# Four-layer graph network on one core: first MLP product as two column halves, full-height low products, window bases in groups of eight, two sum tables in layer 1

**Profiler page.** One profiled execution on the slowest core, in us unless ns is written; L12 is line 12 of the kernel. 1 busy time (PEld: TensorE's weight loads), 2 busy tenths in 40 slices (PEclk: granted clock), 3 DMA queues, 4 the chain that ended last, 5 costly groups with the idle time before them and its releaser, 6 DMA issues. The chain is left out here.

```text
span 5281.8 us, 90715 instructions
## 1 busy us (share of the span) xinstructions
PE 4550.9 (86%) x21470; PEld 3141.7 (59%) x21470; DVE 4164.8 (79%) x9453; ACT 2211.6 (42%) x4712; POOL 2462.5 (47%) x2660
## 2 busy tenths in 40 slices
PE   2788876779999999999999999999999577777776
PEld 0232242357777777777777777777777466666665
DVE  6999945349999999999999999999995454445444
ACT  1777730025555555555555555555552100000000
POOL 1000000025555555555555555555552477777774
PEclk9999978869999999999999999999997555555555
DMA  2211115357777777777877777777782343443332
GB/s 55 88 82 73 73 49 228 134 118 172 176 177 174 174 177 175 172 175 176 177 172 175 176 176 174 175 175 175 174 175 57 75 99 96 98 99 98 96 97 63
DMA packets 560270, 719.35 MB, mean 136 GB/s; under 512 B 201126, under 2 KB 309478, under 8 KB 556262
## 3 DMA queue, kind: packets, MB, share of 16 engines
q1 hardware_dynamic: 501670, 634.62, 47.9%
q0 software_dynamic: 52288, 81.11, 8.5%
q10 hardware_dynamic: 6208, 2.47, 0.2%
HBM read 663.54 MB, written 54.36 MB: 136 GB/s over the span
## 5 line engine op out<-in xcount | busy, mean ns | idle before, releaser
L1309 POOL DMA_INDIRECT attn_rows<-x_twice,attn_idx x808 | 992.4, 1228 | 237.9 <-issue 175.6
L1659 POOL DMA_INDIRECT msg_rows<-a_rows,msg_idx x808 | 826.3, 1023 | 369.0 <-issue 217.1
L1252 ACT CAST attn_z_hi<-attn_z 128x512 fp32r<-128x512 f32 x1010 | 621.4, 620 | 253.2 <-DVE attn_z L1501 247.2
L1501 DVE TENSOR_TENSOR attn_z<-attn_xt,attn_sh 128x512 f32<-128x512 f32 x1010 | 679.1, 689 | 27.5 <-ACT attn_xt L1242 6.5
L1328 POOL TENSOR_TENSOR acc_den<-acc_den,attn_sums 128x256 f32 x808 | 583.8, 722 | 188.8 <-POOL acc_den L1328 151.9
L1697 PE MATMUL msg_at_dst<-msg_bwin,msg_pick 128*128 128x64 f32 x1616 | 397.5, 428 | 318.1 <-DVE msg_pick L1723 290.4
L1697 PEld LDWEIGHTS msg_at_dst<-msg_bwin,msg_pick 128*128 128x128 f32 x1616 | 359.7, 327 | 398.4 <-DVE msg_pick L1723 343.6
L1507 DVE TENSOR_TENSOR attn_z_lo<-attn_z,attn_z_hi 128x512 fp32r<-128x512 f32 x808 | 551.7, 683 | 1.2 <-ACT attn_z_hi L1252 0.8
L1330 POOL MEMSET acc_den<- 128x6656 f32 x1 | 5.6, 5645 | 1057.2 <-POOLq L90 1057.2
L1637 ACT ACTIVATE msg_msg<-msg_pre 128x256 f32<-128x256 f32 x202 | 84.1, 417 | 988.6 <-DVE msg_pre L1738 988.6
L1738 DVE TENSOR_TENSOR msg_pre<-msg_rows,msg_at_dst 128x256 f32<-128x256 f32 x202 | 85.1, 421 | 471.1 <-DMA msg_rows<-a_rows,msg_idx 471.1
(11 more groups left out here) (285 smaller groups left out, 10797.8 us busy)
## 6 DMA issues: line engine op xcount, KB each, us to landing
attn_sh<-in_edge_sh SPq DMA_DIRECT2D x404, 640.0 KB
attn_dst<-dst_scaled SPq DMA_DIRECT2D x202, 256.0 KB
attn_qwin<-q_rows SPq DMA_DIRECT2D x808, 64.0 KB
attn_mask<-dst_step SPq DMA_DIRECT2D x202, 256.0 KB, 3.5
msg_dst<-dst_scaled SPq DMA_DIRECT2D x202, 256.0 KB, 3.2
counts<-chunk SPq DMA_DIRECT2D x15, 3100.0 KB, 9.4
chunk_late<-counts SPq DMA_DIRECT2D x15, 3100.0 KB, 10.6
attn_feat<-in_edge_feat SPq DMA_DIRECT2D x202, 128.0 KB
```

Source lines behind the costliest of these rows:

```text
L1252: nc.scalar.copy(z_hi[p][:, c, :], z[:, c % 2, :]).then_inc(high_sb, 1)
L1309: pool.indirect_dma_start(rows[p][:, t, :], None, dram["x_twice"], bass.IndirectOffsetOnAxis(ap=idx[p][:, t:t + 1], axis=0)).then_inc(rows ...
L1501: dve.tensor_tensor(z[:, c % 2, :], xt[p][:], sh[p][:, c, :], ALU.mult).then_inc(z_ready, 1)
L1659: pool.indirect_dma_start(rows[p][:, t, :], None, dram["a_rows"], bass.IndirectOffsetOnAxis(ap=idx[p][:, t:t + 1], axis=0)).then_inc(rows_ ...
```

**Old kernel.**

| what | before |
|---|---|
| time, median of 3 runs | 5267.86 us (5266.33 to 5270.81) |
| profiled execution, its own time / its span | 5283.47 us / 5281.8 us |
| busy over the span: PE, DVE | 4550.9 us (86%), 4164.8 us (79%) |
| busy over the span: ACT, POOL | 2211.6 us (42%), 2462.5 us (47%) |
| adds of the counting stage, first to last | 179.1 to 736.9 us, 465 adds |
| adds of layer 1's stage, first to last | 832.5 to 1054.7 us, 465 adds |
| stretch 2000 to 2400 us, inside layer 2's loop | PE busy 399.99, DVE 385.58, ACT 224.82, POOL 225.97 us |
| granted PE clock there | 1.00 |

**Computes.**

```python
edge_index = jnp.stack([src, dst])
x = _layernorm(x + _L0_gnn_ref(x, edge_index, ...))   # mean of x[src] per dst, two 64x64 products, batch norm, relu
x = _layernorm(x + _L1_gnn_ref(x, src, dst, W, b))    # sum per dst of x[src] / sqrt(out_deg[src]), then @ W
x = _layernorm(x + _L2_gnn_ref(x, edge_attr_64, edge_attr_9, ...))
x = _layernorm(x + _L3_gnn_ref(x, edge_index, ...))   # relu([x[src], x[dst]] @ W_msg + b), mean per dst

# inside layer 2
wk = mlp2(edge_features, k_w1, k_b1, k_w2, k_b2)      # relu(x @ w1 + b1) @ w2 + b2
wv = mlp2(edge_features, v_w1, v_b1, v_w2, v_b2)
k = tensor_product(x_dst, edge_sh, wk, Cqk)           # w * sum over 64 features and 9 harmonics
v = tensor_product(x_dst, edge_sh, wv, Cv)
attn = einsum('ehd,ehd->eh', q[edge_src], k)          # then a softmax per node over its edges, and v summed by it
```

**Modification.** In layer 2's loop the first MLP product, 64 rows by 512 columns, becomes two products of 64 rows by 256 columns, one on PE's lower row half and one on its upper, into two banks (the second is b_v); the features are loaded as two halves on 128 partitions, and ACT applies the relu in two instructions, which it now does before its third high part. The last low product of each split product runs over all 128 rows, the lower half of its weights being zero. Before b_v is written by the v product, PE waits for that relu. In the sums of layers 0 and 1 the bases are read into registers eight at a time. In layer 1 even and odd groups go to two tables, which are added in four pieces at the start of the next stage.

```diff
@@ setup
-        loads.append((sb["L2_w1"][:, 0:D], dram["L2_k_w1"]))
-        loads.append((sb["L2_w1"][:, D:2 * D], dram["L2_v_w1"]))
+        for rows in (slice(0, D), slice(D, P)):
+            loads.append((sb["L2_w1"][rows, 0:D], dram["L2_k_w1"]))
+            loads.append((sb["L2_w1"][rows, D:2 * D], dram["L2_v_w1"]))
...
+                dve.memset(sb[name + "_lo"][D:P, KC - 1, :].bitcast(F32), 0.0)
@@ sums of layers 0 and 1
+LOADED = 8
 def window_starts(nc, sb, group):
+    last = min(group + LOADED, NG)
     return nc.values_load_multi_w_load_instructions(
-        sb["win_base"][0:1, group:group + 1], engines=[mybir.EngineType.DVE], min_val=0, max_val=(NWIN - 1) * W,
-        skip_runtime_bounds_check_because="each base was clamped to the last window when it was made")[1][0]
+        sb["win_base"][0:1, group:last], engines=[mybir.EngineType.DVE], min_val=0, max_val=(NWIN - 1) * W,
+        skip_runtime_bounds_check_because="each base was clamped to the last window when it was made")[1]
-def add_group(nc, dve, sb, sums, group, added):
-    base = window_starts(nc, sb, group)
+def add_group(nc, dve, sums, group, bases, added, tables):
     i = group % CGR
-    if group:
-        dve.wait_ge(added, group)
-    cols = bass.ds(base, W)
-    return dve.tensor_tensor(sb["acc"][:, :, cols], sb["acc"][:, :, cols], sums[:, :, i * W:(i + 1) * W], ALU.add)
+    turns = len(tables)
+    if group >= turns:
+        dve.wait_ge(added, group - turns + 1)
+    window = tables[group % turns][:, :, bass.ds(bases[group % LOADED], W)]
+    return dve.tensor_tensor(window, window, sums[:, :, i * W:(i + 1) * W], ALU.add)
@@ count_and_sum
-            for g in range(NG):
-                one_hots(g)
+            for g in range(NG + 2 * CGR):
+                if g < NG:
+                    one_hots(g)
                 if g >= 2 * CGR:
-                    add(g - 2 * CGR)
-            for g in range(NG - 2 * CGR, NG):
-                add(g)
+                    if (g - 2 * CGR) % LOADED == 0:
+                        bases = window_starts(nc, sb, g - 2 * CGR)
+                    add(g - 2 * CGR, bases)
@@ weighted_sum
+            dve.memset(sb["acc_odd"][:], 0.0).then_inc(cleared, 1)
...
-                add_group(nc, dve, sb, sums[j % 2], g, added).then_inc(added, 1)
+                if g % LOADED == 0:
+                    bases = window_starts(nc, sb, g)
+                add_group(nc, dve, sums[j % 2], g, bases, added, [sb["acc"], sb["acc_odd"]]).then_inc(added, 1)
@@ layer1, PE and DVE
+                pe.wait_ge(merged, k + 1)
...
+            for k, (a, b) in enumerate(SPANS):
+                cols = slice(a * P, b * P)
+                dve.tensor_tensor(sb["acc"][:, :, cols], sb["acc"][:, :, cols], sb["acc_odd"][:, :, cols], ALU.add
+                                  ).then_inc(merged, 1)
@@ attention_loop: ACT
-                nc.scalar.activation(hid[p][:], b_hid_vt[:], ACT.Relu, bias=sb["L2_b1"][:, 0:1]).then_inc(hid_sb, 1)
+                for half, bank in enumerate((b_hid_vt, b_v)):
+                    nc.scalar.activation(hid[p][:, half * (GE // 2):(half + 1) * (GE // 2)], bank[:, 0:GE // 2], ACT.Relu,
+                                         bias=sb["L2_b1"][:, 0:1]).then_inc(hid_sb, 1)
...
+                    hidden(g + 1, q)
                     high(g + 1, q, 2)
-                    hidden(g + 1, q)
@@ attention_loop: SP and PE
-                sp.dma_start(feat[p][:], dram["edge_feat"][:, edges]).then_inc(feat_in[p], 16)
+                for half in two:
+                    sp.dma_start(feat[p][half * D:(half + 1) * D, :],
+                                 dram["edge_feat"][:, bass.ds(g * GE + half * (GE // 2), GE // 2)]).then_inc(feat_in[p], 16)
...
-                nc.tensor.matmul(b_hid_vt[:], sb["L2_w1"][:], feat[p][:], start=True, stop=True).then_inc(hid_ps, 1)
+                if not is_first(g, 0):
+                    pe.wait_ge(hid_sb, 2 * g)
+                if not (is_first(g, 0) or is_first(g, 1)):
+                    pe.wait_ge(vw_ready, g - 1)
+                nc.tensor.matmul(b_hid_vt[:, 0:GE // 2], sb["L2_w1"][0:D, :], feat[p][0:D, :], start=True, stop=True)
+                nc.tensor.matmul(b_v[:, 0:GE // 2], sb["L2_w1"][D:P, :], feat[p][D:P, :], start=True,
+                                 stop=True).then_inc(hid_ps, 1)
...
-                return nc.tensor.matmul(bank[:], lo[0:D, KC - 1, :], z_hi[p][0:D, KC - 1, :], start=False, stop=True)
+                return nc.tensor.matmul(bank[:], lo[:, KC - 1, :], z_hi[p][:, KC - 1, :], start=False, stop=True)
...
+                    if next:
+                        pe.wait_ge(hid_sb, 2 * (g + 2))
                     split_product(b_v, "L2_Cv", g, p, False).then_inc(v_ps, 1)
...
-                    if next:
-                        pe.wait_ge(hid_sb, g + 2)
```

More of the change, by code:

```diff
@@ L211, in _ @@
                 dve.wait_ge(split, k + 1)
-                dve.tensor_tensor(sb[name + "_lo"][:], paths[name][:], sb[name + "_hi"][:].bitcast(F32), ALU.subtract)
+                for part in ((slice(0, P), slice(0, KC - 1)), (slice(0, D), slice(KC - 1, KC))):
+                    dve.tensor_tensor(sb[name + "_lo"][part], paths[name][part], sb[name + "_hi"][part].bitcast(F32),
+                                      ALU.subtract)
+                dve.memset(sb[name + "_lo"][D:P, KC - 1, :].bitcast(F32), 0.0)
             dve.tensor_scalar(line_scaled[:], line_cur[:], DST_SCALE, None, ALU.mult).then_inc(scaled_done, 1)
@@ L490, in one_hots, with add @@
                 ts.then_inc(hot, 1)
-            def add(g):
+            def add(g, bases):
                 j = g // CGR
@@ L495, in add @@
                     dve.wait_ge(applied, j + 1)
-                add_group(nc, dve, sb, sums[j % 2], g, added).then_inc(added, 1)
-            for g in range(NG):
-                one_hots(g)
+                add_group(nc, dve, sums[j % 2], g, bases, added, [sb["acc"]]).then_inc(added, 1)
+            for g in range(NG + 2 * CGR):
+                if g < NG:
+                    one_hots(g)
                 if g >= 2 * CGR:
-                    add(g - 2 * CGR)
-            for g in range(NG - 2 * CGR, NG):
-                add(g)
+                    if (g - 2 * CGR) % LOADED == 0:
+                        bases = window_starts(nc, sb, g - 2 * CGR)
+                    add(g - 2 * CGR, bases)
             dve.wait_ge(tallied, HB * CHUNKS)
@@ L609, in _ @@
             dve.memset(sb["acc"][:], 0.0).then_inc(cleared, 1)
-            dve.wait_ge(cleared, 1)
+            dve.memset(sb["acc_odd"][:], 0.0).then_inc(cleared, 1)
+            dve.wait_ge(cleared, 2)
             for g in range(NG):
@@ L864, in layer1 @@
         ph = Phase(nc, ctx, "layer1")
-        near_done, biased, scaled, x_sum, turned, evicted, made, q_out, stored = (
-            ph.sem(n) for n in ("near_done", "biased", "scaled", "x_sum", "turned", "evicted", "made", "q_out", "stored"))
+        merged, near_done, biased, scaled, x_sum, turned, evicted, made, q_out, stored = (
+            ph.sem(n) for n in ("merged", "near_done", "biased", "scaled", "x_sum", "turned", "evicted", "made", "q_out", "stored"))
         norm = Norm(nc, ph, sb)
@@ L1162, in attention_loop @@
         rows = [ph.sb(f"rows{p}", [P, TG, 2 * D]) for p in two]
-        feat = [ph.sb(f"feat{p}", [D, GE]) for p in two]
+        feat = [ph.sb(f"feat{p}", [P, GE // 2]) for p in two]
         sh = [ph.sb(f"sh{p}", [P, KC, GE]) for p in two]
@@ L1390, in prepare @@
                 mm.then_inc(xt_ps, 1)
-                pe.wait_ge(feat_in[p], 16 * (n + 1))
-                if is_first(g, 1) or is_first(g, 2):
-                    pe.wait_ge(hid_sb, g)
-                nc.tensor.matmul(b_hid_vt[:], sb["L2_w1"][:], feat[p][:], start=True, stop=True).then_inc(hid_ps, 1)
+                pe.wait_ge(feat_in[p], 32 * (n + 1))
+                if not is_first(g, 0):
[5 more added lines that the diff above has]
+                                 stop=True).then_inc(hid_ps, 1)
             def pick_q(g, n, p):
@@ L1423, in body @@
                     split_product(b_k, "L2_Cqk", g, p, True).then_inc(k_ps, 1)
-                    pe.wait_ge(hid_sb, g + 1)
+                    pe.wait_ge(hid_sb, 2 * (g + 1))
                     if is_first(g, 1):
@@ L1799, in program @@
             table(name, [P, D])
-        table("L2_w1", [D, 2 * D])
+        table("L2_w1", [P, 2 * D])
         table("L2_b1", [2 * D, 1])
@@ L1844, in program @@
             layer0(nc, sb)
+            early_table("acc_odd", [P, 2, HB * P])
             with ExitStack() as summing:
```

**Effect.** The kernel now needs 1.6% less time.

The changed kernel takes 5184.23 us (median of 8 runs, 5170.91 to 5194.2) against 5268.26 us of the kernel before in the same comparison: a ratio of 0.9841 with a 95% interval of 0.9827 to 0.9856, or 84 us less. Its profiled execution took 5195.29 us, with a span of 5193.5 us.

A forecast was written before the change was run, and what follows sets the result against it. It took DVE to set the pace in layer 1's sums, with PE taking over after the change, and in layer 2's loop. Sum: 5268 - 63 - 13 - 4 = 5188 us, between 5160 and 5220.

The forecast's parts named there:

- Layer 1's sums end near PE's pace, 65 us earlier.: Layer 1's sums: steps below 0.33 us let PE take over the pace, ending near 990 instead of 1055, 65 us.
- With two tables an add no longer waits for its neighbour: Layer 1's sums: two tables remove the wait between adds; eight-base reads also remove most register loads; steps below 0.33 us.
- the price of the dependence: Layer 3's adds, which read four bases at once, leave only 0.14 us between dependent adds.
- The merge costs about 2 us, the second clearing is hidden.: Layer 1's tables: the merge's first quarter costs about 2 us; the second clearing hides behind the first chunk.
- 10 us at the end of the counting stage, 3 us before.: Counting stage: one-hots fill DVE, only the 62 adds at its end shorten, 10 us, and perhaps 3 us before.
- Layer 2's loop keeps its time but for 4 us, since DVE paces it.: Layer 2's loop: DVE is busy 385.58 of 400 us, so 14.28 us per group stay but for 0.02 us, 4 us.
- PE saves 0.43 us per group by the halves and 0.35 us by one switch of row height less.: Layer 2's loop: halved product saves about 0.43 us of PE, one row-height switch less about 0.35 us; PE waits longer.
- The way to the other side: Layer 2's loop: relus delay ACT's third high part 0.5 us per group, costing 100 us against 76 gained; slower: 0.04.

**Why the prediction was right, and where its reasons were not.**

The prediction gave 5188 us, between 5160 and 5220; measured were 5184.23 us. The main cause of the gain is that VectorE reads the bases for layer 1's adds eight at a time: with that alone there, and one table, the stage lost 43.9 of its 234.7 us, with the second table alone nothing, with both 67.5. The sum of the prediction, by terms:

- *Layer 1's sums end near PE's pace, 65 us earlier.* Right: that stretch lost 67.5 us, most of the measured 84 us. In the kernel before, each of 465 adds came 0.47 us after the last, 14.6 us for a chunk of 31, and PE, which needs 10.5 us for a chunk, waited: 43.2 us in 13 waits. After the change DVE needs 7.2 us for a chunk and PE 10.6, so PE sets the pace, and at full granted clock (1.00 against 0.91).
- *Why the adds get faster: "With two tables an add no longer waits for its neighbour", and reading eight bases at once takes a register load out of most steps.* The prediction put the tables first, and that order was wrong. With two tables but one base per load the kernel took 0.9993 of the kernel before, the stretch was 236 us, and the step stayed at 0.47 us. With one table and eight bases per load it took 0.9875, and the stretch was 191 us. Only both together give 0.9841 and 167 us. The load of a single base is the pace of the old step; the wait for the neighbour (steps of 0.32 us when the bases are there) lay inside it and shows only when the load is gone. The second table is then worth 18 us, because 11.6 us of dependent adds and loads per chunk are more than PE's 10.5. The prediction took the price of the dependence, a gap of 0.14 us between adds, from layer 3, where the bases are there; that was right (0.13 us here, 0.32 less 0.19). Taken from the old gap of 0.28 us it leaves 0.14 us for the load, as if the two added up. They don't: in the kernel with two tables and single loads the gap stays at 0.28 us, so the load covers the dependence.
- *The merge costs about 2 us, the second clearing is hidden.* Right: 2.1 us more before the first dense product. The clearing ended at 823.1 and the first add, at 824.43, waited 1.37 us for PE.
- *10 us at the end of the counting stage, 3 us before.* Nearly right: 8.0 and 4.5 us. The end got less: the single table is kept there, and eight adds take 3.0 us with their load, 0.375 us each, where 10 us over 62 adds need steps of 0.31. The 4.5 us came with single loads too (592.4 us of one-hot products against 597.6), so they are not the batching's; the likely cause is that the load now stands ahead of the wait for a chunk's sums.
- *Layer 2's loop keeps its time but for 4 us, since DVE paces it.* Right: 4.0 us between the two traces; with the loop's part of the change alone it was 5.9 us, and the kernel took 0.9996 of the time before, with an interval of 5 us either way. That DVE hides the gain was shown by cutting its weighing of the values by 0.27 us per group: that brought 57 us in the changed kernel and 15 us in the kernel before.
- *PE saves 0.43 us per group by the halves and 0.35 us by one switch of row height less.* The first is right, 0.42 us. The second is 0.29 us where nothing else holds PE: the step from v's last high product to the transposes was 0.75 us, and it is 0.46 us in the groups in which ScalarE has read the value weights wv out of the transposes' bank in time. In three of four groups the transposes wait for that, and on average 0.14 us is left of the 0.35. It cost nothing in the end, since PE goes on to wait 0.49 us for u.
- *The way to the other side: the two relus might delay ScalarE's third high part and DVE with it, for 100 us.* They did not: in the changed kernel the relus ran at 2212.45 and 2212.82, the third high part started at 2213.43, 0.04 us after its z was there (2212.70 plus 0.69), and DVE's idle time before its low parts is 0.9 us over the whole loop (1.2 us before).

Two parts were in no term: 2.7 us more of setup, and 8.8 us less after layer 2's loop, in code that is the same. Of these, 5.8 us lie between the last z and layer 3's loop, a part that takes 140 to 148 us over the nine traces, in no order by kernel; 3.1 us lie in layer 3's loop, which differs by more than that between traces of the same code. So the 8.8 us are not put down to the change. Without them the two traces differ by 79.5 us, beside the 80 us of the forecast sum. That this is so near is partly luck: the 2.7 us of setup and the smaller end of the counting stage were made up by larger gains in layer 1's sums and in the one-hot part.

**What to carry to other kernels.**

Where an engine adds at addresses that it reads into registers, look at the step between the adds, not at the semaphore that the trace names as their releaser: here the loads were the pace and the dependence was free until they were batched. Before counting on a faster engine, find what stands right beside it: the 0.42 us per group of 14.2 that the halves saved PE brought 0.02 us, since VectorE set the time, although PE was the engine shown as busy for 100% of the window. PE was close, though: 0.10 us less VectorE work per group and PE had the pace. When testing which engine paces a loop by cutting its work, cut where its result is wanted next, and not where its instructions fill the wait for another engine's answer.

**What the runs showed of the hardware that was not expected.**

- Loads of one base into a register hold VectorE's adds at one per 0.47 us, whether an add depends on the one before or not. The step across a load of eight bases is 0.76 us, with independent adds (882.22 to 882.98) and with dependent ones (in the kernel with one table, from 886.89, where the last of eight starts by their 2.42 us, to 887.65). Against the 0.16 us of a step without a load, an estimate from these steps is 0.31 us for a load of one and 0.60 us for a load of eight, 0.08 us a base.
- The idle time and releaser of a row can name a dependence that isn't there: with two tables and single loads the rows still give 0.28 us idle, released by the add to the other table.
- The unchanged loop of layer 3 took 1089 us in the profiled run of the kernel before and 1050 us in the run with single loads (4146.7 to 5197.4), with 823 and 784 us of GpSimd busy; its gathers took 1023 and 974 ns on average. The kernel before took 5268 us in one comparison and 5238 us in another, which would fit, but it was not traced in the second; what makes the gathers differ stays open.
